# Self-attention stacks with rows six partitions apart, and another order of maxima and scores

## What was changed

Row j of the six pairs now goes to partitions j, j+6, j+12 and so on of the stack. The order of the contraction rows is the same in both stacks, so the products are the same. Each store has a semaphore of its own, and the loads of a part follow its store, between the stores of other parts. The first maximum stands before the cross step 0 (MAX_AT -0.4, was 3.5) and the pace is 0.6 of a step for each unit (was 0.4). The context's statistics, normalisation and first key block move to 20.2, 26.0 and 30.9 (were 0.3, 20.3 and 27.2). 11 score units lie in the cross steps, from 26.2 on, where 16 did, from 22.5 on. The tail has the other 29 units in another order, and the key blocks are spread over it.

```diff
-CONTEXT, CONTEXT_FIRST = (0.3, 20.3, 27.2), (-9.0, -6.0, -1.0)
-MAX_AT, MAX_PACE = 3.5, 0.4
-SCORES_AT, SCORES_PACE, SUMS_LAG = 22.5, 0.5, 1.05
-IN_CROSS, HEAD_LAG = 16, 1.3
+CONTEXT, CONTEXT_FIRST = (20.2, 26.0, 30.9), (-9.0, -6.0, -1.0)
+MAX_AT, MAX_PACE = -0.4, 0.6
+SCORES_AT, SCORES_PACE, SUMS_LAG = 26.2, 0.5, 1.05
+IN_CROSS, HEAD_LAG = 11, 1.3
...
-TAIL = [*units(16, 16), ("x_sums", 32), *units(17, 17), ("x_sums", 33), *units(18, 18), ("sc_k", 4), *units(19, 19),
-        ("x_head", 1), *units(20, 20), ("s_sums", 1), *units(21, 21), ("x_T",), ("s_head", 1), *units(22, 22), ("x_out",),
-        ("r_stats",), *units(23, 24), ("sc_k", 5), *units(25, 26), ("r_norm",), *units(27, 29), ("sc_k", 3), ("sc_k", 7),
-        ("r_T",), *units(30, 31), ("r_logits",), ("r_best",), ("s_sums", 2), *units(32, 39), ("r_places",),
-        ("s_head", 2), ("r_slots",), ("s_sums", 3), ("sc_k", 1), ("s_head", 3), ("sc_k", 6), ("s_outT",), ("sc_k", 2),
-        ("s_out",)]
+TAIL = [*units(11, 12), ("x_sums", 32), *units(13, 14), ("x_sums", 33), *units(15, 16), ("sc_k", 4), *units(17, 18),
+        ("x_head", 1), *units(19, 19), ("sc_k", 5), ("s_sums", 1), *units(20, 20), ("x_T",), *units(21, 21), ("s_head", 1),
+        *units(22, 22), ("x_out",), ("r_stats",), *units(23, 24), ("sc_k", 1), *units(25, 27), ("r_norm",), ("sc_k", 3),
+        *units(28, 28), ("sc_k", 7), ("r_T",), *units(29, 29), ("s_sums", 2), *units(30, 31), ("r_logits",), ("r_best",),
+        ("s_head", 2), *units(32, 34), ("sc_k", 6), *units(35, 37), ("r_places",), *units(38, 39), ("sc_k", 2), ("s_sums", 3),
+        ("r_slots",), ("s_head", 3), ("s_outT",), ("s_out",)]
...
-                        for j in range(3):
-                            for qk_ in range(2):
...
-                                sp.dma_start(scratch["parts"][qk_, j, :, :].rearrange("(c p) s -> p c s", p=P),
-                                             part[qk_][:, j, :, :]).then_inc(stored.sem, 16)
-                        sp.wait_ge(stored.sem, stored.of(sec.s, 6 * 16))
-                        for qk_, order in enumerate((Q_PARTS, K_PARTS)):
-                            for j, p in enumerate(order):
-                                sp.dma_start(stack[qk_][j * HS:(j + 1) * HS, :, :],
-                                             scratch["parts"][qk_, p, :, :].rearrange("(h d) s -> d h s", d=HS)
-                                             ).then_inc(stacked.sem, 16)
+                        def store(qk_, p):
...
+                            sp.dma_start(scratch["parts"][qk_, p, :, :].rearrange("(c p) s -> p c s", p=P),
+                                         part[qk_][:, p, :, :]).then_inc(stored[qk_][p].sem, 16)
+
+                        def load(qk_, p):
+
+                            sp.wait_ge(stored[qk_][p].sem, stored[qk_][p].of(sec.s, 16))
+                            for j, part_ in enumerate((Q_PARTS, K_PARTS)[qk_]):
+                                if part_ == p:
+                                    sp.dma_start(stack[qk_][j:MAXROW:NPART, :, :],
+                                                 scratch["parts"][qk_, p, :, :].rearrange("(h d) s -> d h s", d=HS)
+                                                 ).then_inc(stacked.sem, 16)
+
+                        for move, qk_, p in ((store, 0, 0), (store, 1, 0), (store, 0, 1), (load, 0, 0), (store, 1, 1),
+                                             (load, 1, 0), (store, 0, 2), (load, 0, 1), (store, 1, 2), (load, 1, 1),
+                                             (load, 0, 2), (load, 1, 2)):
+                            move(qk_, p)
```

More of the change, by code:

```diff
@@ L337, in attention_and_routing @@
         rested = C_("rests_made", 4)
-        stored = C_("parts_stored", 6 * 16)
+        stored = [[C_(f"part_stored_{n}{p}", 16) for p in range(3)] for n in "qk"]
         stacked = C_("parts_stacked", 2 * NPART * 16)
@@ L421, in _ @@
-                        sp.wait_ge(stored.sem, stored.of(sec.s, 6 * 16))
-                        for qk_, order in enumerate((Q_PARTS, K_PARTS)):
-                            for j, p in enumerate(order):
-                                sp.dma_start(stack[qk_][j * HS:(j + 1) * HS, :, :],
-                                             scratch["parts"][qk_, p, :, :].rearrange("(h d) s -> d h s", d=HS)
-                                             ).then_inc(stacked.sem, 16)
+                        def store(qk_, p):
+                            if p < 2:
+                                sp.wait_ge(rounded.sem, rounded.of(sec.s, 2 * p + qk_ + 1))
+                            else:
+                                sp.wait_ge(rested.sem, rested.of(sec.s, 2 + qk_ + 1))
+                            sp.dma_start(scratch["parts"][qk_, p, :, :].rearrange("(c p) s -> p c s", p=P),
+                                         part[qk_][:, p, :, :]).then_inc(stored[qk_][p].sem, 16)
```

## What the kernel has to compute

```python
scores = jnp.einsum('bhqd,bhkd->bhqk', q, k) / SCALE          # self, 16 heads of 16
scores = jnp.where(causal_mask, -1e12, scores)
attn = jnp.einsum('bhqk,bhkd->bhqd', softmax(scores), v)
...
attn = jnp.einsum('bhid,bhjd->bhij', qn, kn)                   # cross, 4 heads of 64, 1601 + 512 keys
out = jnp.einsum('bhij,bhjd->bhid', softmax(masked attn), v)
...
x = x + _L0_attn_ref(_layernorm(x), ...)
x = x + _L0_xattn_ref(ctx_768, _layernorm(x), mask, ...)
x = x + _L0_ffn_ref(_layernorm(x), ...)
```

## The kernel as it stood

| quantity | value |
|---|---|
| device time, median of 3 runs (lowest to highest) | 2106.01 us (2100.42 to 2109.14) |
| the profiled execution's own time; its span | 2111.36 us; 2109.6 us |
| TensorE busy | 1842.7 us, 87% of the span |
| VectorE, ScalarE, GpSimd busy | 54%, 37%, 19% |
| TensorE idle and granted clock, 440 to 470 us (maxima) | 3.50 us, 1.00 |
| TensorE idle and granted clock, 524 to 570 us (tail) | 2.48 us, 0.96 |
| TensorE idle and granted clock, 616 to 640 us | 8.37 us, 0.79 |
| DMA, 584 to 591 us; 605.0 to 629.5 us | 283 and 286 GB/s; 112 to 121 GB/s |
| load of the query stack, of the key stack, issue to landing | 9.1 us, 20.6 us (median) |

### Profiler output for the unedited kernel

The page is one execution under the profiler, slowest core; times in us unless marked ns, Lnnn a source line. Parts: engine busy times, 40 slices in busy tenths (PEclk is TensorE's granted clock), DMA queues, the critical chain, the costliest instruction groups (busy, mean ns, idle before and its releaser), DMA issues. The chain is left out here.

```text
span 2109.6 us, 29443 instructions
## 1 busy us (share of the span) xinstructions
PE 1842.7 (87%) x11426; PEld 1009.5 (48%) x11426; DVE 1134.6 (54%) x2408; ACT 781.5 (37%) x1210; POOL 391.0 (19%) x404
## 2 busy tenths in 40 slices
PE   3779799889989997999789978997899948999997
PEld 2336235533643364346334633462355335867766
DVE  7626764676568655855685568466844631202111
ACT  1034353435334534453445344534443703031130
POOL 1004001500240034003400240033005010303213
PEclk8679999999999999999999999999999968999999
DMA  7506101700170017002600250034000003523322
GB/s 255 58 12 108 16 2 41 122 3 2 41 123 1 2 54 112 1 1 80 85 2 21 80 65 2 21 83 50 2 11 8 2 14 116 129 92 70 90 55 30
DMA packets 101260, 108.70 MB, mean 52 GB/s; under 512 B 9112, under 2 KB 95970, under 8 KB 101129
## 3 DMA queue, kind: packets, MB, share of 16 engines
q1 hardware_dynamic: 87232, 87.07, 20.5%
q0 software_dynamic: 9984, 12.75, 3.4%
q10 hardware_dynamic: 3920, 7.19, 0.9%
HBM read 70.85 MB, written 38.34 MB: 52 GB/s over the span
## 5 line engine op out<-in xcount | busy, mean ns | idle before, releaser
L613 ACT ACTIVATE pr_x<-psum,key_bias,k_inv 128x512 f32<-128x512 f32 x416 | 299.9, 773 | 344.9 <-PE psum L876 344.9
L1152 DVE TENSOR_TENSOR xn_x<-xn_x,pr_x 128x1024 f32<-128x1024 f32 x240 | 292.2, 1218 | 48.2 <-ACT pr_x L613 45.0
L876 PE MATMUL psum<-qT,xk 64*64 64x512 f32 x2176 | 304.9, 633 | 2.0 <-DVE sumT_x L1157 1.6
L887 PE MATMUL psum<-pr_x,xv 64*64 64x512 f32 x2176 | 292.5, 608 | 0.0
L1027 DVE TENSOR_REDUCE nmax<-psum 128x1 f32<-128x512 f32 (+3 forms) x512 | 222.6, 485 | 116.9 <-PE psum L739 115.4
L597 ACT ACTIVATE pr_s<-psum 128x512 f32<-128x512 f32 x320 | 174.4, 609 | 176.4 <-PE psum L739 99.5
L726 PE MATMUL psum<-k_stack,q_stack 96*128 96x512 bf16 (+3 forms) x512 | 128.8, 333 | 91.9 <-DMA k_stack<-parts 60.4
L491 POOL TENSOR_TENSOR inv_r<-var_r,minus_half 128x4 f32<-128x4 f32 x8 | 8.1, 1007 | 917.4 <-DVE var_r L1002 917.4
L1359 PE MATMUL psum<-w,hT 128*128 128x256 f32 x768 | 166.4, 379 | 0.0
L1347 PE MATMUL psum<-xeT,w 128*128 128x384 f32 x512 | 165.8, 486 | 0.0
L1405 DVE TENSOR_TENSOR oe<-psum,b 128x512 f32<-128x512 f32 x24 | 16.6, 692 | 274.6 <-PE psum L1359 274.6
(11 more groups left out here) (224 smaller groups left out, 2481.4 us busy)
## 6 DMA issues: line engine op xcount, KB each, us to landing
w<-in_L_ffn_w SPq DMA_DIRECT2D x16, 1024.0 KB, 9.8
parts<-pr_s SPq DMA_DIRECT2D x48, 256.0 KB, 2.4
q_stack<-parts SPq DMA_DIRECT2D x48, 256.0 KB, 9.1
k_stack<-parts SPq DMA_DIRECT2D x48, 256.0 KB, 20.6
cb<-in_ctx SPq DMA_DIRECT2D x8, 1152.0 KB
xe<-expert_in SPq DMA_DIRECT2D x8, 792.0 KB, 6.3
expert_in<-xn_x ACTq DMA_DIRECT2D x12, 512.0 KB, 8.3
xn_s<-in_x SPq DMA_DIRECT2D x8, 512.0 KB, 4.8
```

Source lines behind the costliest of these rows:

```text
L613: nc.scalar.activation(pr_x[:, (2 * i + hh) % NPX, :], SX(k - 2 + hh), ACT.Exp, bias=bias, scale=k_inv[:, j * XH + h:j * XH + h + 1]).then ...
L876: mm(dst[to:to + XD, :], xk[lo:lo + XD, hp, j * P + to:j * P + to + XD], qT[lo:lo + XD, hp, :], start=True, stop=True, tile_position=(lo, to),
L887: mm(SUMS[rt][to:to + XD, :], xv[lo:lo + XD, j, 2 * hp + hh, :], pr_x[lo:lo + XD, (2 * i + hh) % NPX, :], start=j == 0, stop=j == KT - 1, ...
L1152: V.tensor_tensor(added, both_heads(i - 1) if j == 1 else added, both_heads(i), ALU.add).then_inc(tiles_added.sem, 1)
```

## On the chip

New time over old: 0.9596, so faster.

The changed kernel takes 2019.66 us (median of 4 runs, 2019.25 to 2020.74), against 2104.85 us for the kernel before (median of 4): a ratio of 0.9596, with a 95% interval of 0.9575 to 0.9617. The profiled execution has a span of 2017.5 us, 92.1 us less than before, where the profiled execution was at the slow end (2111.36 us). The instruction counts of the two kernels are the same but for a few records.

What follows compares the result with a forecast made beforehand. The prediction took TensorE to set the time where the change acts. It summed 65 us (stacks) + 15 (maxima) - 5 (tail waits) = 75 us, 2106 - 75 = 2031 us, with a range of 1990 to 2085 us.

Steps and rivals of the forecast that it cites:

- The wait for the stacks: TensorE before the first maximum: 7.80 us plus about 3 us of slow clock, in seven batches; at most 76 us, 65 counted.
- the seven that the sum had: The batches with a following one, each taken to pay the wait for the stacks: 7 x (7.8 + 3) = 76 us.
- Loads with spread rows would be 1.6 times faster: Stack loads with rows six partitions apart: 18 us, not 29 us, landing near 613 us, so the gap goes almost wholly.
- Earlier loads alone would leave the gap: Loads behind their own stores, from about 592 us, would still end near 621 us or later; first maximum about 614 us.
- The spread maxima would give 15 us: Cross steps: maxima at 1.67 a step, not 2.5, would remove some 15 of TensorE's 20.6 us wait for VectorE's maxima.
- waits in the tail would cost 5 us: Tail: 5 us allowed for new waits; moving the context's statistics and the scores adds no TensorE work.
- 10 were forecast: New order of steps: the sum's 15 us from the spread maxima against 5 us for new waits in the tail.

## Review

### Why the time came out near the prediction

**The main cause is the speed of the loads into the stacks, set by which partitions one transfer writes.** Each transfer of 256 KB wrote 16 adjacent partitions, and the twelve of a batch ran at 103 to 133 GB/s with the DMA engines busy throughout; with rows six apart they ran at 192 to 236 GB/s. With that one line changed in the kernel before, the time fell from 2105.6 to 2042.2 us, 63 of the 85 us. With it undone in the changed kernel, the time was 2097.1 us. The other 22 us come from the new order of steps, which has to have the early loads with it.

- *The wait for the stacks, 7.8 us in a batch, with a drop of the clock behind it, is worth at most 76 us, and 65 us of it would be gained.* Right. The wait summed to 60.4 us and is gone; the rows alone were worth 63 us. It was paid in eight sections of the pipeline and not in the seven that the sum had. After the wait the same eight matmuls took 1.93 us, after the change 1.04 us.
- *Loads with spread rows would be 1.6 times faster.* Right in the way and a little low: about 220 against 115 GB/s in the bursts, 1.9 times. The reason given was only that traffic over all partitions ran faster, at 283 GB/s, which is 2.6 times the 108 GB/s of the loads; the 1.6 was not worked out from it, so that it came near is partly luck. Rows three apart show what counts. In partitions 0 to 47 they gave 130 to 148 GB/s, in 48 to 95, 196 to 231. The two halves have the same spacing, but the fullest group of partitions holds three rows in the one and two in the other, if a group is four neighbours and the four 32 higher, and partitions from 64 on have groups of their own. The Trainium skill has this as its port map (page "SBUF — State Buffer", section "Door 1: The DMA port swizzle"), and the traces agree with it at two, three and four rows in the fullest port; they do not agree with a count of the ports reached. The counters of the ports themselves are not in a trace, so the map is inferred from rates.
- *Earlier loads alone would leave the gap.* Right: with earlier loads, the new order and adjacent rows, TensorE still waited 63.4 us in seven sections. What the prediction left open is what they add to spread rows. In the old order they add nothing (2042.07 against 2042.17 us). In the new order they are worth 34.6 us: with the loads held back behind all stores the stacks came 3.02 us late in one batch and 20.1 us late in all, as the first maximum is wanted four cross steps earlier. So this part pays only for what the order spends.
- *The spread maxima would give 15 us, and waits in the tail would cost 5 us.* This is the step that missed, by a mis-sized term on each side, and the two partly cancelled. The order as a whole is worth 22.4 us (2042.1 to 2019.7 us) where 10 were forecast. With the old tail put back into the changed kernel the time was 2003.6 us. So the spread maxima with the later context and scores are worth 38 us, and the new tail costs 16 us of it, by medians; by the ratios to the kernel before on each of the two chips it is 45 and 23 us. The gain was too low because only the wait for maxima was counted, which fell by 20.7 us. The wait for the context's copies fell too, from 18.3 to 1.6 us, and one of 6.9 us for the cross exponentials went. Some 10 us of the gain is faster work and not a shorter wait: TensorE was busy for 1827.9 us with spread rows and early loads alone, and for 1817.4 us with the spread maxima and the old tail. The cost was too low because no wait was named. Those that came with the new tail are the head sums (7.6 to 13.0 us), the exponentials (3.6 to 10.9 us) and the last two copies before the output projection (0.8 to 9.4 us and 0.9 to 6.9 us), which has no key block left beside it. That projection also runs at a dropped clock, 5.41 us in place of 3.62 us, but over the whole kernel TensorE is busy for 5.4 us less with the new tail than with the old, so the tail's cost lies in waits.

Not settled is how the gain of 38 us or more divides between the pace of the maxima and the place of the context's work, which were not run apart, and what it costs that the scores now start 2.0 cross steps after the step that sends the maxima to DRAM and not 2.4 (26.2 against 24.2, 22.5 against 20.1 in the list of steps). TensorE waits 15.0 us for the last maximum and 11.0 us for the maxima's way through DRAM, against 0.9 and 4.4 us before; with the old tail these are 15.0 and 9.4 us, so they come with the spread maxima and not with the tail.

### What to carry to other kernels

When a burst of transfers keeps the DMA engines busy and still moves a third of what other transfers of the same kernel move, look at the partitions that one transfer writes: where the contraction order is free, spread the rows of each transfer, here by one slice in an access pattern. A transfer that must land before a point is worth nothing beyond that point; an order of work that asks for the data earlier has to be paid by an earlier start, and the two have to be judged together. Keep some independent matmuls between the last short dependent steps of a stage: used up earlier they leave those steps to wait, which cost 16 us or more here.

### What was not expected of the hardware

A wait of 3.02 us ahead of the first maximum was followed by the slow clock as fully as one of 7.80 us: eight matmuls took 1.93 us in place of 1.04 us in both, and the granted clock was 0.50 for the 5.6 us behind the one and the 5.7 us behind the other. Three waits of 0.98, 1.24 and 0.94 us with little work between them came with a projection at 5.41 us in place of 3.62 us. So a short wait can cost a good part of its own length again in the work behind it, though not each time: 20.1 us of such waits in seven sections came with 6.6 us more busy time over the whole kernel.

Rows three apart ran at two rates in one burst, 130 to 148 GB/s for partitions 0 to 47 and 196 to 231 GB/s for 48 to 95. Spacing by itself is thus not what the rate follows.
